# A four-layer decoder on eight cores: mixtures, head and cross attentions in other forms, and some of L3's cross attention made in the first block

**Profile.** The page is one execution under the profiler, slowest core; times in us unless marked ns, Lnnn a source line. Parts: engine busy times, 40 slices in busy tenths (PEclk is TensorE's granted clock), DMA queues, the critical chain, the costliest instruction groups (busy, mean ns, idle before and its releaser), DMA issues. The chain is left out here.

```text
span 427.5 us, 6942 instructions; the slowest of 8 cores (415.7 to 427.5 us)
## 1 busy us (share of the span) xinstructions
PE 340.8 (80%) x2526; PEld 220.2 (52%) x2526; DVE 201.9 (47%) x677; ACT 133.6 (31%) x300; POOL 70.3 (16%) x90
## 2 busy tenths in 40 slices
PE   0799997996088898796787585999977886577996
PEld 0577773674045454343244253778842443335785
DVE  3855787638847724496724245312157243232000
ACT  3366645453012042101151331212122522403441
POOL 1411221000002100001001000096312001000872
PEclk9999999859559999999998686999998999767999
DMA  7970000000000002990000000594055000002000
GB/s 190 292 255 2 2 2 2 0 0 2 1 2 0 2 3 59 294 333 5 2 2 0 2 1 0 113 207 79 2 183 209 2 2 1 2 0 94 5 2 12
DMA packets 11506, 25.26 MB, mean 59 GB/s; under 512 B 968, under 2 KB 8400, under 8 KB 10192
## 3 DMA queue, kind: packets, MB, share of 16 engines
q1 hardware_dynamic: 11472, 24.82, 20.5%
HBM read 24.61 MB, written 0.20 MB: 58 GB/s over the span
## 5 line engine op out<-in xcount | busy, mean ns | idle before, releaser
L140 PE MATMUL psum<-still 128*128 128x512 bf16 x200 | 54.9, 420 | 5.8 <-PEq L1632 1.4
L1510 PE MATMUL psum<-L_ffn_hT,experts_L_ffn 128*128 128x256 f32 x192 | 49.7, 405 | 4.6 <-DVE L_ffn_hidden L1586 4.4
L1510 PEld LDWEIGHTS psum<-L_ffn_hT,experts_L_ffn 128*128 128x128 f32 x192 | 38.4, 204 | 12.2 <-issue 6.0
L140 PEld LDWEIGHTS psum<-still 128*128 128x128 bf16 x200 | 20.5, 107 | 32.2 <-issue 15.8
L128 DVE TENSOR_TENSOR x<-x,psum 128x256 f32<-128x256 f32 (+1 forms) x10 | 5.3, 526 | 58.8 <-PE psum L1533 42.6
L1498 PE MATMUL psum<-L_ffn_hidden,experts_L_ffn 128*128 128x256 f32 x128 | 31.0, 380 | 1.0 <-POOL L_ffn_hidden L1452 1.0
L1586 DVE TENSOR_TENSOR L_ffn_hidden<-L_ffn_gate,psum 128x512 f32<-128x512 f32 x17 | 11.7, 688 | 32.7 <-ACT L_ffn_gate L1548 32.5
L1498 PEld LDWEIGHTS psum<-L_ffn_hidden,experts_L_ffn 128*128 128x128 f32 x128 | 24.2, 190 | 4.8 <-POOL L_ffn_hidden L1452 1.5
L1452 POOL TENSOR_TENSOR L_ffn_hidden<-L_ffn_hidden,L_ffn_spread 128x512 f32<-128x512 f32 x16 | 20.0, 1266 | 34.7 <-DMA L_ffn_spread<-scratch 27.5
L1005 DVE TENSOR_REDUCE L_attn_nmax<-psum 128x16 f32<-128x2048 f32 x9 | 20.4, 2287 | 5.6 <-PE psum L782 2.9
L1458 POOL TENSOR_TENSOR L_ffn_hidden<-L_ffn_hidden,L_ffn_spread 128x512 f32<-128x512 f32 x16 | 20.0, 1271 | 16.2 <-DMA L_ffn_spread<-scratch 13.3
(11 more groups left out here) (438 smaller groups left out, 619.0 us busy)
## 6 DMA issues: line engine op xcount, KB each, us to landing
experts_L_ffn<-in_L_ffn_experts SPq DMA_DIRECT2D x4, 1536.0 KB, 17.1
L_ffn_spread<-scratch SPq DMA_DIRECT2D x8, 512.0 KB, 13.5
experts_L_ffn<-in_L_ffn_experts SPq DMA_DIRECT2D x4, 1024.0 KB, 11.2
w_L_attn<-in_L_attn SPq DMA_DIRECT2D x1, 1360.5 KB, 10.5
x<-in_x SPq DMA_DIRECT2D x4, 256.0 KB, 6.7
experts_L_ffn<-in_L_ffn_experts SPq DMA_DIRECT2D x4, 256.0 KB, 6.0
L_ffn_spread<-scratch SPq DMA_DIRECT2D x1, 1024.0 KB, 4.6
w_L_xattn<-in_L_xattn SPq DMA_DIRECT2D x1, 833.0 KB, 15.9
```

Of the source, the lines that this page charges most:

```text
L140: pe.matmul(net.psum[:, bank, :], net.still[:, 0:P], net.still[:], start=True, stop=True)
L1510: last = pe.matmul(up_ps(n, i)[:, j * S:(j + 1) * S], piece(n, j, i), hT[:], start=True, stop=True)
```

**Old kernel.**

| | before |
|---|---|
| median time (3 runs) | 430.16 us |
| lowest, highest | 429.33, 430.89 us |
| the profiled execution: its own time | 428.79 us |
| its span (core 3, the slowest; the others 415.7 to 427.3) | 427.5 us |
| PE busy | 340.8 us (80%) |
| DVE busy | 201.9 us (47%) |
| ACT busy | 133.6 us (31%) |
| POOL busy | 70.3 us (16%) |
| mean granted TensorE clock of the cores | 0.896 to 0.928 |

**Task.**

```python
# L3 cross attention: each weight is W plus a low-rank product
def lora_linear(x, W, b, A, B):
    return x @ W.T + b + x @ A.T @ B.T * SCALING          # SCALING 1/16
kv = lora_linear(feature, Wf, bf, Af, Bf)                  # feature: the context, 64 x 128
# L2 mixture: 64 experts, 8 of them per token, width 64, and a shared one
h = silu(x @ gate_e) * (x @ up_e);  routed += w_e * (h @ down_e)
# L3 mixture: 8 experts, 2 of them per token, width 512
logits = x @ Wr.T;  w_e = top-2 of softmax(logits), made to sum to one
h = gelu(x @ W1[e].T + b1[e]);  out += (h @ W2[e].T + b2[e]) * w_e
```

**Change tried.**

- L3 cross attention: the merged weights, keys and values are made at the end of the first block, for `net.ahead_*`.
- L3 mixture: a function of its own. The router's weights multiply the sum of each expert (`y_ps`) on VectorE, not `hidden` on GpSimd; four steps of "up" lie ahead of the routing; the result goes out from inside the block.
- L2 mixture: three steps of the gated product lie inside the router's chain (`meanwhile`); the ring of `hidden` has 12 places for 8, "down" starts 11 steps behind, and fewer `hold`s precede it.
- L1 mixture: four expert outputs of one tile are multiplied on ScalarE and summed by TensorE; the shared experts and the bias rows share a bank.
- Attentions: the maxima are split in two bfloat16 parts for three; ScalarE runs a small `Exp` early; masks go into PSUM earlier; the `hold`s are placed otherwise.
- First block: the key bias is added on VectorE, not by a matmul; the order of turns differs; GpSimd takes the later `x_normal_turn`s; three quarters of the moments for L0's quantised layer are made here.

```diff
@@ first block @@
-                    pe.matmul(x_s_ps(c), ones[:], key_bias[:, DUO * c:DUO * (c + 1)].rearrange("o b t c -> o (b t c)"), start=True, stop=False)
+                def bias_turn(_):
+                    for t in range(T):
+                        dve.scalar_tensor_tensor(key_bias[:, :, t, :], bias_ps.rearrange("p (b c) -> p b c", c=C), x_scale,
+                                                 keep[:, t, :].unsqueeze(1).to_broadcast([P, ALL, C]), ALU.mult, ALU.mult).then_inc(bias_ready, 1)
...
+                pe.wait_ge(x_s_step, 2 * (CROSS - 1))
+                for n, (left, right) in enumerate((("Aq", "Bq"), ("Af", "Bk"), ("Af", "Bv"), ("Ap", "Bp"))):
+                    pe.matmul(low_ps[:, n * P:(n + 1) * P], ahead[left], ahead[right], start=(n == 0), stop=False)
+                pe.wait_ge(ident16_ready, 1)
+                pe.matmul(low_ps, ident16[:], ahead["whole"], start=False, stop=True).then_inc(low_psum, 1)
+                pe.wait_ge(x_pT_ready, CROSS)
+                hold(pe, net, 1, 2)
+                pe.wait_ge(merged_ready, 1)
+                pe.wait_ge(doubled, 2)
+                pe.matmul(k_ps, merged["Wk"], net.ctxT[:, 0:C], start=True, stop=True).then_inc(ahead_k_psum, 1)
+                pe.matmul(v_ps, net.ctxT2[:, 0, :], merged["Wv"], start=True, stop=False)
+                pe.matmul(v_ps, ident, ahead["bv"], start=False, stop=True).then_inc(ahead_v_psum, 1)
@@ cross attentions of L2 and L3 @@
+                act.activation(warmed[:], net.of_lane[:, 0:1], ACT.Exp).then_inc(warm, 1)
-                parts = [mparts[:].rearrange("p t (i x) -> p i t x", x=32)[:, :, :, EACH * j:EACH * (j + 1)] for j in range(3)]
+                high, low = (mparts[:].rearrange("p t (i x) -> p i t x", x=32)[:, :, :, EACH * j:EACH * (j + 1)] for j in range(2))
...
+                hold(pe, net, 4, 1)
                 pe.wait_ge(hT_ready, 1)
                 pe.matmul(q_ps, W["Wq"], hT[:], start=True, stop=True).then_inc(q_psum, 1)
+                hold(pe, net, 4, 2)
...
+                for _ in range(5):
+                    pe.matmul(ps[:, 4, :], net.still[:, 0:P], net.still[:], start=False, stop=False)
@@ mixture(), now L2's alone (and L3 attention's gated layer) @@
-    PAIR, RING, WEIGHTS_AT, DOWN_FROM, LAG = 2, 8, 1, 6, 2
+    PAIR, RING, WEIGHTS_AT, DOWN_FROM, LAG = 2, 12, 3, 11, 2
-                        hold(pe, net, 2, 14)
+                        hold(pe, net, 2, 3)
-                    router.vector(dve)
-                if gated:
-                    for n in range(steps):
-                        gated_step(n)
+                    router.vector(dve, gated_step)
+                for n in range(3 if E else 0, steps):
+                    gated_step(n)
@@ L1 mixture @@
+                for e in range(WIDE):
+                    act.activation(product[:, e, :], quad_ps(COPIED, 1)[:, e * P:(e + 1) * P], ACT.Copy, scale=twice[:, e:e + 1]).then_inc(product_ready, 1)
-                        for t in range(T):
+                        for t in range(1 if q == COPIED else T):
@@ L3 mixture @@
+                for n in range(steps + LAG):            # AHEAD 4, LAG 5
+                    if n == AHEAD:
+                        routing_turn()
+                    if n < steps:
+                        up(n)
+                    if n >= LAG:
+                        down(n - LAG)
...
+                for e in range(E):
+                    dve.wait_ge(down_done, each * (e + 1))
+                    if e == 0:
+                        dve.wait_ge(spread_loaded, 16)
+                    out = total if e == 0 else part
+                    own.done(dve.tensor_tensor(out[:], y_ps(e), spread[:, e, :], ALU.mult))
@@ L0's quantised layer @@
+                hold(pe, net, 3, 7)
                 pe.wait_ge(amax_ready, 1)
                 pe.transpose(amax_ps, amax[:].to_broadcast([P, P]), net.ident).then_inc(amax_psum, 1)
+                hold(pe, net, 3, 6)
@@ head attentions @@
+                act.activation(warmed[:], of_lane[:, 0:1], ACT.Exp).then_inc(warm, 1)
-                own = Steps(dve, m_step, 0, 9)
+                own = Steps(dve, m_step, 0, 5)
```

More of the change, by code:

```diff
@@ L99, with norm_scales @@
 NORM_STEPS = norm_steps(T)
-def norm_scales(dve, net, sem, some=slice(0, T), before=0):
+def norm_scales(dve, net, sem, some=slice(0, T), before=0, known=0):
     tiles = some.stop - some.start
     own = Steps(dve, sem, 1, before)
-    for n in range(some.start, some.stop):
+    for n in range(some.start + known, some.stop):
         own.done(dve.bn_aggr(net.moments[:, n, :], net.stats[:, n, :]))
@@ L269, in _, with x_normal_turn @@
                         pool.tensor_tensor(on[:], raw[:, duo % 2, :, 0:D], rms[:].unsqueeze(2).to_broadcast([P, ROWS, D]), ALU.mult).then_inc(on_ready, 1)
+                def x_normal_turn(c):
+                    pool.wait_ge(x_centred, 1 if TT * (c + 1) <= EARLY else 2)
+                    pool.wait_ge(x_hT_psum, c - 1)
+                    for t in range(TT):
+                        n = c * TT + t
+                        pool.tensor_scalar(x_h[:, c % 2, t, :], net.x[:, n, :], net.rstd[:, n:n + 1], x_nmr[:, n:n + 1],
+                                           ALU.mult, ALU.add).then_inc(x_h_ready, 1)
                 pool.wait_ge(ctx_ready, 1)
@@ L710, in head_attention @@
         p = sb("p", [P, 3, H16, P])
-        nmax, rest = sb("nmax", [P, 4, H16]), sb("rest", [P, T, H16])
+        nmax = sb("nmax", [P, 4, H16])
+        warmed, warm = sb("warmed", [P, 1]), sem("warm")
         mz = sb("mz", [P, T, 4 * P], BF16)
@@ L770, in _, with late @@
             def _(pe):
+                def late(bank):
+                    for i in range(4):
+                        pe.matmul(ps[:, bank + i, :], ident_bf, net.late_keys[:], start=True, stop=False)
                 def scores(bank, queries, keys, masked):
-                    if masked:
-                        for i in range(4):
-                            pe.matmul(ps[:, bank + i, :], ident_bf, net.late_keys[:], start=True, stop=False)
                     for i in range(4):
@@ L1104, in cross_attention @@
         onT = sb("onT", [P, S])
[L1105 to L1111, removed]
+        W = {full: net.ahead_merged[:, n * P:(n + 1) * P] for n, full in enumerate(("Wq", "Wk", "Wv", "Wo"))} if lora else w
+        PARTS_CLEARED, ALL_CLEARED = (1, 1) if lora else (2, 4)
         cleared, norm_step, tail_step = sem("cleared"), sem("norm_step"), sem("tail_step")
@@ L1388, in vector @@
         own.settle()
+        if meanwhile:
+            meanwhile(2)
         if self.normed is not None:
@@ L1398, in vector, with mixture @@
             dve.sem_inc(self.routed, 1)
-def mixture(nc, net, name, E=0, take=0, groups=0, normed=None, kind="gated", shared=0, rows=None):
-    PAIR, RING, WEIGHTS_AT, DOWN_FROM, LAG = 2, 8, 1, 6, 2
+def mixture(nc, net, name, E=0, take=0, groups=0, normed=None, shared=0, rows=None):
+    PAIR, RING, WEIGHTS_AT, DOWN_FROM, LAG = 2, 12, 3, 11, 2
     w = net.weights[name]
     ps, ident = net.psum, net.ident
-    gated = kind == "gated"
-    parts = 3 if gated else 2
+    parts = 3
     experts = net.experts[name] if E else None
@@ L1411, in mixture @@
     steps = own_first + units // PAIR
-    per_row = 2 if gated else 1
     with layer(nc, net, name) as (sem, sb):
@@ L1424, in mixture @@
             wT = sb("wT", [E, S])
-            n_spread = units if gated else E
-            spread = sb("spread", [P, n_spread, S])
+            spread = sb("spread", [P, units, S])
             router = Router(name, w, E, take, groups, normed, sem, sb)
@@ L1466, in _ @@
                     sp.wait_ge(w_stored, 16)
-                    if gated:
-                        by_half = net.scratch[0:E, :].rearrange("(u j) s -> j u s", j=2)
-                        for q in range(4):
-                            part = slice(q * units // 4, (q + 1) * units // 4)
-                            for j in range(2):
-                                sp.dma_start(spread[j * P // 2:(j + 1) * P // 2, part, :],
-                                             by_half[j:j + 1, part, :].rearrange("j u s -> (j u) s").partition_broadcast(P // 2)).then_inc(spread_loaded[q], 16)
-                    else:
-                        sp.dma_start(spread[:], net.scratch[0:E, :].partition_broadcast(P)).then_inc(spread_loaded[0], 16)
+                    by_half = net.scratch[0:E, :].rearrange("(u j) s -> j u s", j=2)
+                    for q in range(4):
+                        part = slice(q * units // 4, (q + 1) * units // 4)
+                        for j in range(2):
+                            sp.dma_start(spread[j * P // 2:(j + 1) * P // 2, part, :],
+                                         by_half[j:j + 1, part, :].rearrange("j u s -> (j u) s").partition_broadcast(P // 2)).then_inc(spread_loaded[q], 16)
             @block.tensor
@@ L1697, in _ @@
                 tail.done(dve.tensor_tensor(bias[:], w["bs"][:, 0:P], w["bs"][:, P:2 * P], ALU.add))
```

(16 more changed lines are left out.)

422 lines of the change are left out of this document (274 added, 148 removed).

**After the run.** The kernel now needs 7.4% less time.

| | before | changed |
|---|---|---|
| ratio of the times | | 0.9257, 95% interval 0.9181 to 0.9333 |
| the profiled execution: its own time | 428.79 us | 399.71 us |
| its span (slowest core) | 427.5 us | 397.9 us (core 2; the others 387.8 to 396.4) |
| PE busy | 340.8 us | 332.2 us |
| DVE busy | 201.9 us | 202.4 us |

The kernel is 7.4% faster, by about 32 us, to 398 us; the forecast was 401, range 392 to 413.

A forecast was written before the change was run, and what follows sets the result against it. TensorE was taken to set the pace in the two large mixtures, engine-to-engine latency elsewhere. The terms sum to -31.6 us; as waits grow elsewhere, 29 was counted on: 401 us, range 392 to 413.

The forecast's parts named there:

- three gated products within the router's chain: L2 mixture: three gated steps let five "up" steps pass there; with the deeper ring covering the spread, -7 us.
- the weights were expected 2 us later: L2 mixture: the gated steps delay the router's weights by 2 us, which the deeper ring then covers.
- four steps ahead of the router: L3 mixture: with weights wanted only behind "down", closes TensorE's router wait, low clock and 14 dummy matmuls; about -9 us.
- the earlier output: L3 mixture: sending the result out earlier saves 1 us.
- The wait for the merged weights: L3 cross attention: rows ready at 359.0, transposes start at 361.67; removing this gap gives -2.6 us.
- One bfloat16 part less: L3 cross attention: one bfloat16 part fewer saves 0.4 us.
- the clock, put at 2: L3 cross attention: matmuls that ran at clock 0.53 speed up under the holds, -2 us.
- the table load: L3 cross attention: the exponential's table load of 1.28 us was half on the path; -0.6 us.
- L2's cross attention: L2 cross attention: has all of L3 cross attention's gains but the first, the wait before the transposes; -3 us.
- The attentions of L1, L2 and L3: The three head attentions: -3 us together.
- gains from shorter turns: First block: shorter turns gain time, but the added merges offset it; 0 us in all.
- the merges at its end: End of the first block: the added merges run past VectorE's end, offsetting the shorter turns; 0 us in all.

**Why the prediction came out as it did.**

The main cause of the 32 us is that TensorE stands still less, and so keeps its clock, in three stages that make up 24.1 us: L2's mixture (-8.7 us), L3's mixture (-8.6) and L3's cross attention (-6.8).

- L2's mixture, forecast -7, measured -8.7 (61.9 to 53.2 us). The reason given was that three gated products within the router's chain let TensorE's "up" steps go on. With these products put behind the chain again, and the transposes of the router's weights back at their old step, the stage took 59.1 and 59.7 us: TensorE waited 4.43 us, and the next step ran at half speed (3.75 us for 1.89). The kernel before had 4.45 and 3.75 at that place. That is 6.2 us shown. The rest, 2.5 us, is left for the deeper ring, the later "down" and 11 dummy matmuls less, which were not tried apart. One step failed to the good side: the weights were expected 2 us later. VectorE's chain did grow by 2.2 us, but the weights left for DRAM 15.8 us behind the stage's start, not 17.3, since no stalled step of TensorE stood before their transposes any more.
- L3's mixture, forecast -9, and -1 for an output sent earlier, measured -8.6 in all (44.2 to 35.6 us). The reason was named as two things, four steps ahead of the router and weights that only multiply the experts' sums. With two steps ahead the stage took 37.2 us, so the lead is worth 1.6. For the other 7.0 no run puts the old form back, and they are weighed by rows alone. From the first "up" to the last "down" of the slowest core, TensorE's waits fell from 2.6 us to none and the dummy matmuls from 3.2 to 0.6. The clock was worth 2.7: one core of the kernel before kept it behind the same wait for the router and took 41.5 us. By these rows that is an estimate of 7.9 of the 8.6. The 1 us for the earlier output is a term that did not show: from the end of the last "down" to the end of the span the slowest core takes 4.1 us before and 4.1 after.
- L3's cross attention, forecast -5.6, measured -6.8 (24.6 to 17.8 us). The wait for the merged weights, put at 2.6, is 2.7 by the rows: the transposes start 5.3 us into the stage before and 2.6 after. One bfloat16 part less, put at 0.4, gave 0.4: from the end of the maxima to the next matmul it is 0.94 us before and 0.50 after. The term that was too small is the clock, put at 2: with the 0.6 for the table load taken as forecast, some 3 us are left for it, and with the dummy matmuls between the steps taken out again the stage took 2.5 us more. With the merges put back into the stage it took 4.7 to 6.2 us more, but that run also lost the clock at a point where the kernel before still had it (a projection of 1.22 us for 0.70), so it overstates them.
- L2's cross attention: forecast -3, measured -3.2 (21.7 to 18.5 us), of which the dummy matmuls are 2.0.
- The attentions of L1, L2 and L3 were put at -1 each. They gained 1.8, 3.7 and nothing. The sum for L2's had no term for GpSimd, which in the changed kernel waits until VectorE has made its part of the keys. With that wait taken out L2's attention took 1.5 us longer on cores that had the same clock in both, and 3.2 on a core whose clock then fell behind it; VectorE's two operations for the keys took 2.24 us beside GpSimd's product, 0.60 alone. The row of 2.24 us for two operations of 256 columns stood in the trace of the kernel before, beside one of 0.35 us for a single such operation in L3's attention.
- The first block was put at 0, "gains from shorter turns" against the merges at its end, and lost 5.6 us in the profiled execution (108.9 to 114.5). This is the step that missed most: it had no term for the clock. Part of the 5.6 is the draw of that execution. Over the 32 cores of four executions with this first block, 17 took 107.6 to 111.3 us, where the eight cores before took 107.6 to 110.7, and 15 took 113.8 to 117.6. TensorE waits 2.15 us for the first probabilities of L0's cross attention on all 32; from 78 to 105 us the clock stood at its lower level for 4 to 9 us in all on the 17 and for 16 to 20 on the 15. With ten more dummy matmuls in the wait it was 0 to 6 us, and the block took 104.9 to 107.8 us on all eight cores. The wait is not the whole cause: with the key bias made on TensorE again it was 0.7 us or nothing, and two of eight cores still took 114.5 and 118.5 us; the kernel before had the lower level for 7 to 16 of these 27 us with no wait over 1.2 us from 70 to 100 us. Why it stays down longer on some cores is open. The merges at the end of the block cost some 2 us, by the run without them.
- The three stages without a run of their own came out near their terms: L0's quantised layer -1.1 for -1, L1's mixture -1.7 for -2, L1's cross attention +0.7 for none.
- That the total came within 3 us of the forecast is in part luck, for the misses cancel: the 5.6 us lost in the first block stand against 2.7 more than forecast in L2's attention, 1.7 in L2's mixture and 1.2 in L3's cross attention. The stages add up to -29.3 us and the ratio of the times gives -32, against 29 counted on. The slowest core, which sets the time, was 5.0 us over the median span of the cores before (427.5 against 422.5) and 5.1 after (397.9 against 392.8).

On the keys and GpSimd, the Trainium skill's page "SBUF — State Buffer", section "Who interferes with whom", says that VectorE's `tensor_scalar` can run in a two-port mode, and that in such a mode it and a GpSimd instruction exclude each other: whoever issues first has the shared ports for its whole instruction, and the other is blocked for as long. The trace agrees in the size: GpSimd's product lasts 1.93 us and VectorE's pair grows by 1.64 us. In which mode the pair ran no row shows.

**What to carry to other kernels.**

Price a stretch of small matmuls by the clock that it may run at, and not by its waits alone: the changed first block, with and without the longer hold, took 104.9 to 117.6 us, and the longer the clock stayed low in it the longer it took; ten matmuls on zeroes in a wait of 2.15 us kept all eight cores at 107.8 or less. Where a long chain on VectorE holds up a PSUM bank, put the reads of that bank within the chain; it was worth 6.2 us here. Where two operations of one kind cost several times what one does elsewhere in the same trace, look at what GpSimd does at that moment. Where a block's time has two clusters over the cores, read several executions before a loss or gain of a few us is named.

**What the runs showed of the hardware.**

- The clock behind the same wait differs from core to core in one execution: with the changed first block the mean granted clock from 85 to 110 us was 0.50 to 0.86 over 32 cores, and the block's time had two clusters, 107.6 to 111.3 and 113.8 to 117.6 us, with nothing in between.
- The granted clock fell to 0.50 without a long wait: in the kernel before, core 3's TensorE had no wait over 0.73 us from 70 to 100 us, was busy 13.00 of the 13 us from 82 to 95, and had a clock of 0.50 in them.
- A wait of 1.55 us in L3's mixture, behind two dummy matmuls, left the clock at 1.00; one of 1.98 us in the kernel before was followed at once by matmuls at the lower level (1.2 GHz) on six cores and at the upper (2.4 GHz) on two; one of 4.43 us in L2's was followed by matmuls at the lower.
- Two VectorE operations of 128x256 took 0.60 us alone and 2.24 us beside a GpSimd product, which itself took 1.93 us there and 1.89 alone: VectorE paid for nearly all of it.
